# A GNN block on eight cores: dummy products at the start placed two and two around the first products on the adjacency and x, in place of five and one

## The chip, the cores and the metric

The kernel runs on the 8 cores of one Trainium2 chip. Each core has a share of the batch (16 of the 128 graphs) and all the weights, and no core waits for another. The metric is the device time in microseconds of the slowest core; lower is better.

## What is computed

Four graph layers follow each other on x (128 graphs, 128 nodes, 256 features) with one adjacency per graph, each with a residual and a layer norm:

```
x = layernorm(x + GCN(x, adj))            # relu(adj @ (x @ W1) + b1), relu(adj @ (x @ W2) + b2), adj @ (x @ W3) + b3
x = layernorm(x + Hypergraph(x, adj))     # incidence H = (adj != 0); D^-1 H B^-1 H^T (x @ W^T) + b, twice
x = layernorm(x + Attention(x, adj))      # softmax over the nodes of the masked scores' row sums, times v
x = layernorm(x + Diffusion(x, adj))      # transition = adj * exp(leaky_relu(..)), rows normalised; two hops, relu
```

The two things of it that the change touches are the first products of the GCN (adj @ x, then times W1) and the incidence of the hypergraph layer, H = (adj != 0), with the edge sizes B = sum of H.

## The kernel before

A core takes its 16 graphs in 8 pairs. A pair goes through some 40 steps, and the steps of the 8 pairs are interleaved. The order is written out by hand: for each engine there is a table (`PE_PLAN`, `ACT_PLAN`, `DVE_PLAN`, `POOL_PLAN`, `SP_PLAN`) that gives each step of each pair a number, and `in_order` sorts the steps of an engine by that number. Nothing else of the number is used: it is a key for sorting, and each engine issues its steps in that order and waits on semaphores for what a step needs.

Matrix products that need full precision are made as three products of split operands (`mm3`, lines 589 to 592: hi by hi, lo by hi, hi by lo in the kernel before). ScalarE (ACT) makes the hi part, VectorE (DVE) the lo part.

The start of the program on each engine:

- GpSimd (POOL) makes `ident`, a 128x128 identity. TensorE (PE) waits for it and then runs 9 products of `ident` by itself into a bank that nobody reads (line 841, `WARM_UP`), and after them the groups `setup_fill0` to `setup_fill5`, three such products each (line 584, `FILL`). A product of 128x128 in plain float32 shows as two MATMUL records in the trace, so a group has 6 records and the warm-up has 18.
- `k` of pair 0 (line 711) multiplies the incidence `incT` with its weighted copy `incT_w`; DVE makes `incT` and `edge_inv` (lines 1153 and 1159), POOL makes `incT_w` (line 1416) and then its last column (line 1410).
- `ax` of pair 0 (line 653) multiplies x by the adjacency, in two halves with a bank for each. ACT copies each half (`ax_hi`, line 854), DVE makes the lo part (`ax_lo`, line 1112), and `h1` of pair 0 (lines 590 to 592) is the first product by W1, which needs both and the split W1 (`setup_w1`).
- SyncE (SP) issues all transfers, in the order of its table.

The results go through eight PSUM banks that are taken in turn: `take` gives use number n bank n modulo 8 and waits until the reader of use n - 8 is done. A group of dummy products takes one turn, so their number ahead of a step shifts the banks of all that follow.

Of the kernel before, what the change touches and what calls it, by code (L numbers as in the profile page):

```python
# [22 lines left out]
CORES = 8  # L23
WARM_UP = 9
FILL = 3
FILLS = 6
P = 128
G = 2
EPS = 1e-5
# [3 lines left out]


PE_PLAN = {
    "setup_fill5": 4.53,
    "setup_fill3": 5.76,
    "setup_fill4": 7.00,
    "setup_fill1": 7.64,
    "setup_fill2": 8.29,  # L40
    "k": (8.94, 12.42, 22.15, 33.98, 70.96, 82.17, 102.65, 108.98),
    "ax": (9.38, 12.85, 13.72, 17.61, 35.12, 38.26, 48.30, 56.52),
    "setup_fill0": 10.24,
    "h1": (11.01, 15.99, 19.34, 26.47, 39.12, 43.71, 55.11, 69.56),
    "s2": (14.58, 20.74, 24.85, 32.58, 45.11, 52.30, 75.85, 82.61),
    "deg": (17.39, 26.26, 47.38, 64.10, 81.09, 94.06, 113.12, 119.03),
# [64 lines left out]
}  # L111
DVE_PLAN = {
    "setup_w1": 4.98,
    "incidence": (5.58, 8.41, 15.65, 16.00, 30.30, 41.29, 77.68, 99.91),
    "edge_inv": (5.98, 8.81, 16.28, 22.77, 39.01, 52.77, 84.24, 100.31),
    "ax_lo": (10.46, 14.68, 18.23, 24.02, 36.83, 42.63, 51.58, 61.35),
    "setup_w2": 11.43,
    "h1_lo": (13.30, 19.71, 23.02, 29.70, 43.23, 50.30, 64.92, 78.48),
# [1422 lines left out]
```

## Time and profile before

| | us |
|---|---|
| median of 3 runs | 224.43 (224.39 to 224.56) |
| the profiled execution | 224.65 |
| span of its slowest core (core 2) | 222.9 |
| spans of the eight cores | 221.5 to 222.9 |
| TensorE busy on core 2 | 213.4 (96% of the span) |
| VectorE, ScalarE, GpSimd busy | 170.0, 157.7, 127.8 |

A span runs from a core's first to its last instruction; some 1.75 us of the measured time lie around it (224.65 less 222.9). Times in rows are us from the span's start. A row of the timeline that says x18 merges 18 instructions of one kind. Matmuls are pipelined, so the records overlap: two neighbours start 0.11 to 0.22 us apart while each shows 0.28 us or more, and pace is read from starts, not from durations.

### The profile page before, as it was taken

The numbers are of one execution on the slowest core, as the hardware profiler recorded it, in microseconds if no ns is written. First come the engines' busy times: TensorE is split into PE (matmuls) and PEld (weight loads), VectorE is DVE, ScalarE is ACT, GpSimd is POOL, SyncE is SP. The second block draws the span as 40 slices with busy tenths as digits, with TensorE's granted clock in tenths as the row PEclk, the third lists the DMA queues.
The fourth block names the chain that finished last, engine by engine and source line by source line (L and its number), as shares of the span: only waits on it lengthen the run. The fifth ranks groups of instructions, "written<-read, shape, count | busy, mean of one in ns | idle before, by whom it ended". The sixth has DMA issues, their size and how long they took to land.

```text
span 222.9 us, 5344 instructions; the slowest of 8 cores (221.5 to 222.9 us)
## 1 busy us (share of the span) xinstructions
PE 213.4 (96%) x1656; PEld 207.6 (93%) x1656; DVE 170.0 (76%) x531; ACT 157.7 (71%) x374; POOL 127.8 (57%) x236
## 2 busy tenths in 40 slices
PE   7999999999999999999999999999999999999960
PEld 7999979999998999999999999999999999999940
DVE  2155664888687979597888986889979879987984
ACT  3086866899897479795688827888847778877740
POOL 1201373979999859894657548483385335346063
PEclk9999999999999999999999999999999999999996
DMA  3998651301000000000000000000000100201112
GB/s 114 265 274 137 228 143 26 94 3 49 3 0 0 4 0 4 0 0 3 1 0 4 0 0 4 1 3 0 0 3 1 47 4 0 94 6 47 47 50 94
DMA packets 9407, 9.79 MB, mean 44 GB/s; under 512 B 1442, under 2 KB 8100, under 8 KB 9380
## 3 DMA queue, kind: packets, MB, share of 16 engines
q1 hardware_dynamic: 9380, 9.45, 15.0%
q8 instruction: 14, 0.23, 0.5%
q14 instruction: 13, 0.11, 0.2%
HBM read 7.35 MB, written 2.10 MB: 42 GB/s over the span
## 4 chain that ended last, share of the span: by engine, by line
PE 92%; POOL 3%; issue 2%; DVE 1%; ACT 0%; POOLq 0%
PE bank L590 20%; PE bank L592 20%; PE bank L591 20%; PE bank L605 6%; PE bank L752 3%; PE bank L653 3%; PE bank L598 3%; PE bank L821 3%; PE bank L827 3%; PE bank L584 2%; PE bank L841 2%; PE bank L711 2%; PE bank L770 1%; PE bank L628 1%; PE bank L804 1%
## 5 line engine op out<-in xcount | busy, mean ns | idle before, releaser
L884 ACT ACTIVATE x<-x,ln_shift,ln_rstd 128x256 f32<-128x256 f32 x48 | 26.1, 595 | 4.2 <-POOL ln_shift L1429 4.2
L1425 POOL TENSOR_TENSOR ln_rstd<-ln_var_eps,neg_half 128x2 f32<-128x2 f32 x31 | 23.7, 766 | 2.6
L1422 POOL TENSOR_SCALAR ln_var_eps<-ln_mean_var 128x2 f32<-128x2 f32 x31 | 8.0, 257 | 22.9 <-DVE ln_mean_var L1097 21.6
L956 ACT ACTIVATE h_act<-bank,hyp_b_col 128x256 f32<-128x256 f32 x32 | 13.4, 470 | 9.4 <-PE bank L592 5.8
L590 PE MATMUL bank<-w_hop_hi,x3T_hi 128*128 128x256 f32 x64 | 19.1, 299 | 0.0
L590 PE MATMUL bank<-w2c_hi,hT_hi 128*128 128x258 f32 x64 | 19.1, 298 | 0.0
L590 PE MATMUL bank<-kxT_hi,hyp_w1T_hi 128*128 128x256 f32 x64 | 18.6, 290 | 0.0
L591 PE MATMUL bank<-w2c_lo,hT_hi 128*128 128x258 f32 x64 | 18.2, 284 | 0.0
L592 PE MATMUL bank<-w2c_hi,hT_lo 128*128 128x258 f32 x64 | 18.1, 283 | 0.0
L592 PE MATMUL bank<-w_hop_hi,x3T_lo 128*128 128x256 f32 x64 | 18.0, 281 | 0.0
L591 PE MATMUL bank<-w_hop_lo,x3T_hi 128*128 128x256 f32 x64 | 18.0, 281 | 0.0
L591 PE MATMUL bank<-kxT_lo,hyp_w1T_hi 128*128 128x256 f32 x64 | 17.9, 279 | 0.0
L592 PE MATMUL bank<-kxT_hi,hyp_w1T_lo 128*128 128x256 f32 x64 | 17.9, 279 | 0.0
L1091 DVE BATCH_NORM_STATS2 ln_stats<-x 128x6 f32<-128x256 f32 x48 | 17.8, 413 | 0.0
L1458 POOL TENSOR_TENSOR alphaT<-e_exp,adjT 128x256 f32<-128x256 f32 x8 | 6.0, 752 | 20.0 <-ACT e_exp L1022 20.0
L1105 DVE TENSOR_TENSOR hT_lo<-h_act,hT_hi 128x512 fp32r<-128x512 f32 x16 | 13.3, 829 | 2.9 <-ACT hT_hi L854 2.8
L1416 POOL TENSOR_TENSOR incT_w<-incT,edge_inv 128x256 f32<-128x256 f32 x8 | 5.4, 672 | 14.9 <-DVE edge_inv L1159 14.7
L1403 POOL TENSOR_TENSOR adjT_parts_lo<-adjT,adjT_parts_hi 128x256 fp32r<-128x256 f32 x8 | 7.8, 977 | 8.2 <-ACT adjT_parts_hi L854 8.2
L591 PEld LDWEIGHTS bank<-w2c_lo,hT_hi 128*128 128x128 f32 x64 | 12.2, 190 | 0.0
L592 PEld LDWEIGHTS bank<-w2c_hi,hT_lo 128*128 128x128 f32 x64 | 12.2, 190 | 0.0
L591 PEld LDWEIGHTS bank<-w_hop_lo,x3T_hi 128*128 128x128 f32 x64 | 12.1, 189 | 0.1
L590 PEld LDWEIGHTS bank<-w_hop_hi,x3T_hi 128*128 128x128 f32 x64 | 12.1, 188 | 0.1
(191 smaller groups left out, 865.6 us busy)
## 6 DMA issues: line engine op xcount, KB each, us to landing
x_in<-in_x SPq DMA_DIRECT2D x8, 256.0 KB, 4.9
out<-y SPq DMA_DIRECT2D x7, 256.0 KB, 2.2
adjT<-in_adjT SPq DMA_DIRECT2D x8, 128.0 KB, 6.1
x<-in_w SPq DMA_DIRECT2D x3, 256.0 KB, 6.7
qkv<-in_w_hop SPq DMA_DIRECT2D x2, 384.0 KB, 7.2
h_act<-in_hyp_w1T SPq DMA_DIRECT2D x1, 512.0 KB, 7.0
y_pair<-in_hyp_w2T SPq DMA_DIRECT2D x1, 512.0 KB, 11.9
w_qkv_raw<-in_w_qkv SPq DMA_DIRECT2D x1, 384.0 KB, 8.0
```

The source lines that it names most:

```text
L590: mm(dst, lhsT[0], rhs[0], start=start, stop=False)
L591: mm(dst, lhsT[0], rhs[1], start=False, stop=False)
L592: return mm(dst, lhsT[1], rhs[0], start=False, stop=stop)
L598: last = turn(dst[:, at:at + N], src[:, g, c * P:(c + 1) * P], ident[:])
L605: last = mm(dst[:, at:at + N], src[:, g, c * P:(c + 1) * P], mix[:, g, 0:N], start=True, stop=True)
L884: nc.scalar.activation(buf[p][:, g, :], buf[p][:, g, :], ACT.Identity, bias=shift[n][p][:, g:g + 1], scale=rstd[n][p][:, g:g + 1]).then_in ...
L956: last = nc.scalar.activation(h_act[p][:, h, :], bank_of(f"widen{half}", p)[:, i * G * N:(i + 1) * G * N], ACT.Relu, bias=hyp_b1_col[:, h: ...
L1091: v.bn_stats(stats[n][p][:, g, :], src).then_inc(stated[n].sem, 1)
L1105: v.tensor_tensor(dst, src, hi.bitcast(F32), ALU.subtract).then_inc(done.sem, 1 if done.per == 1 or done is hT_lo else 2)
L1403: gp.tensor_tensor(flat(adjT_parts[p][1]), flat(adjTs[p]), flat(adjT_parts[p][0]).bitcast(F32), ALU.subtract).then_inc(adjT_lo.sem, 1)
L1422: gp.tensor_scalar(var_eps[n][p][:], mean_var[n][p][:, :, 1], EPS, None, ALU.add).then_inc(averaged[n].sem, 1)
L1425: gp.tensor_tensor(rstd[n][p][:], var_eps[n][p][:], neg_half[:], ALU.pow).then_inc(rooted[n].sem, 1)
```

## The change

Six groups of dummy products become four, and two of them stand ahead of `k` and `ax` of pair 0 (before: five) and two behind (before: one). On DVE `incidence` and `edge_inv` of pair 0 go ahead of the split of W1, and those of pair 1, whose numbers are changed too, go behind `ax_lo` of pair 0. No other row of any table is changed; three lines are gone from the file, so line numbers after it are lower by 3.

```diff
-FILLS = 6
 PE_PLAN = {
-    "setup_fill5": 4.53,
-    "setup_fill3": 5.76,
-    "setup_fill4": 7.00,
-    "setup_fill1": 7.64,
-    "setup_fill2": 8.29,
-    "k": (8.94, 12.42, ...
-    "ax": (9.38, 12.85, ...
-    "setup_fill0": 10.24,
+    "setup_fill0": 4.50,
+    "setup_fill1": 4.60,
+    "setup_fill2": 5.70,
+    "setup_fill3": 5.80,
+    "k": (5.50, 12.42, ...
+    "ax": (5.60, 12.85, ...
 DVE_PLAN = {
     "setup_w1": 4.98,
-    "incidence": (5.58, 8.41, 15.65, ...
-    "edge_inv": (5.98, 8.81, 16.28, ...
+    "incidence": (4.88, 10.51, 15.65, ...
+    "edge_inv": (4.93, 10.56, 16.28, ...
     "ax_lo": (10.46, 14.68, ...
```

TensorE at the start of the program, before (a product of `ident` by `ident` is a dummy product, L711 is `k`, L653 `ax`, L590 to L592 `h1` of pair 0):

```order
L841 MATMUL bank<-ident 128x128 x9
L584 MATMUL bank<-ident 128x128 x15
L711 MATMUL bank<-incT_w,incT 128x129 x2
L653 MATMUL bank<-adjT,x_in 128x128 x4
L584 MATMUL bank<-ident 128x128 x3
L590 MATMUL bank<-axT_hi,w_hi 128x256
```

And with the change:

```order
L838 MATMUL bank<-ident 128x128 x9
L581 MATMUL bank<-ident 128x128 x6
L708 MATMUL bank<-incT_w,incT 128x129 x2
L650 MATMUL bank<-adjT,x_in 128x128 x4
L581 MATMUL bank<-ident 128x128 x6
L587 MATMUL bank<-axT_hi,w_hi 128x256
```

Ahead of `k` nine products (three groups) are gone, and behind `ax` three have come in; everything from `h1` of pair 0 on stands in the order of before.

DVE at the start of the program, with buffer numbers and the semaphores that each waits for, before (L1153 and L1159 are the incidence and the inverse of its sizes, L1053 splits a weight, L1112 is `ax_lo`):

```order
L1053 TENSOR_TENSOR w1_lo<-x30,w1_hi 128x512 [waits weights_hi]
L1153 TENSOR_SCALAR incT0,edge_size0<-adjT0 128x128 [waits adj_loaded0]
L1153 TENSOR_SCALAR incT0,edge_size0<-adjT0 128x128
L1159 RECIPROCAL edge_inv0<-edge_size0 128x2 [waits inc_made]
L1153 TENSOR_SCALAR incT1,edge_size1<-adjT1 128x128 [waits adj_loaded1]
L1153 TENSOR_SCALAR incT1,edge_size1<-adjT1 128x128
L1159 RECIPROCAL edge_inv1<-edge_size1 128x2 [waits inc_made]
L1112 TENSOR_TENSOR axT0_lo<-bank6,axT0_hi 128x256 [waits ax_hi]
L1112 TENSOR_TENSOR axT0_lo<-bank7,axT0_hi 128x256 [waits ax_hi]
L1053 TENSOR_TENSOR w2_lo<-x31,w2_hi 128x512 [waits weights_hi]
```

And with the change:

```order
L1150 TENSOR_SCALAR incT0,edge_size0<-adjT0 128x128 [waits adj_loaded0]
L1150 TENSOR_SCALAR incT0,edge_size0<-adjT0 128x128
L1156 RECIPROCAL edge_inv0<-edge_size0 128x2 [waits inc_made]
L1050 TENSOR_TENSOR w1_lo<-x30,w1_hi 128x512 [waits weights_hi]
L1109 TENSOR_TENSOR axT0_lo<-bank3,axT0_hi 128x256 [waits ax_hi]
L1109 TENSOR_TENSOR axT0_lo<-bank4,axT0_hi 128x256 [waits ax_hi]
L1150 TENSOR_SCALAR incT1,edge_size1<-adjT1 128x128 [waits adj_loaded1]
L1150 TENSOR_SCALAR incT1,edge_size1<-adjT1 128x128
L1156 RECIPROCAL edge_inv1<-edge_size1 128x2 [waits inc_made]
L1050 TENSOR_TENSOR w2_lo<-x31,w2_hi 128x512 [waits weights_hi]
```

Pair 1's incidence has moved behind both instructions of `ax_lo`, and from the split of W2 on the order is that of before.

`ax` of pairs 1 and 2 on TensorE, before:

```order
L653 MATMUL bank4<-adjT1,x_in1 128x128 [waits x_loaded1,adj_loaded1]
L653 MATMUL bank4<-adjT1,x_in1 128x128 x3
L653 MATMUL bank5<-adjT2,x_in2 128x128 [waits x_loaded2,adj_loaded2,k_sb]
L653 MATMUL bank5<-adjT2,x_in2 128x128 x3
L590 MATMUL bank6<-w2_hi,h1T0_hi 128x256 [waits h1_lo,weights_lo_dve,ax_lo]
```

And with the change:

```order
L650 MATMUL bank2<-adjT1,x_in1 128x128 [waits x_loaded1,adj_loaded1,k_sb]
L650 MATMUL bank2<-adjT1,x_in1 128x128 x3
L650 MATMUL bank3<-adjT2,x_in2 128x128 [waits x_loaded2,adj_loaded2,ax_lo]
L650 MATMUL bank3<-adjT2,x_in2 128x128 x3
L587 MATMUL bank4<-w2_hi,h1T0_hi 128x256 [waits h1_lo,weights_lo_dve,ax_lo]
```

With two turns fewer taken ahead of them, `ax` of pair 1 has the bank of `k` of pair 0 and waits for its copy (`k_sb`), which in the kernel before `ax` of pair 2 did.

## Rows read from the trace of the kernel before

**Rows 1.** The spans and mean granted TensorE clock of cores 2 and 5.

```profile
core 2: 222.9 us, clock 0.992
core 5: 221.5 us, clock 0.989
```

**Rows 2.** The page's chain that ended last, by engine.

```profile
PE 92%; POOL 3%; issue 2%; DVE 1%; ACT 0%; POOLq 0%
```

**Rows 3.** What TensorE waited for, core 2: us in total, times, longest.

```profile
PE bank L827 <- DVE hop L1295: 1.0, 1, 1.0
```

**Rows 4.** Timeline of TensorE, core 2: start, us, engine, line, operation, count [idle].

```profile
1.53 4.21 PE L841 MATMUL bank<-ident 128*128 128x128 f32 x18 [1.53 <-POOL neg_half L1362]
5.53 4.57 PE L584 MATMUL bank<-ident 128*128 128x128 f32 x30
9.94 0.61 PE L711 MATMUL bank<-incT_w,incT 128*128 128x129 f32 x4
10.39 1.06 PE L653 MATMUL bank<-adjT,x_in 128*128 128x128 f32 x8
11.28 0.83 PE L584 MATMUL bank<-ident 128*128 128x128 f32 x6
12.02 0.35 PE L590 MATMUL bank<-axT_hi,w_hi 128*128 128x256 f32 x1
12.21 0.28 PE L591 MATMUL bank<-axT_lo,w_hi 128*128 128x256 f32 x1
...
13.54 0.61 PE L711 MATMUL bank<-incT_w,incT 128*128 128x129 f32 x4
```

**Rows 5.** The same timeline of core 5.

```profile
1.52 3.82 PE L841 MATMUL bank<-ident 128*128 128x128 f32 x18 [1.52 <-POOL neg_half L1362]
5.18 3.51 PE L584 MATMUL bank<-ident 128*128 128x128 f32 x30
...
10.61 0.36 PE L590 MATMUL bank<-axT_hi,w_hi 128*128 128x256 f32 x1
```

**Rows 6.** Timeline of TensorE, core 2, where two products with `ident` precede L590.

```profile
66.50 0.38 PE L777 MATMUL bank<-ident,deg_inv 128*128 128x128 f32 x2
66.64 0.36 PE L590 MATMUL bank<-kxT_hi,hyp_w1T_hi 128*128 128x256 f32 x1
66.84 0.28 PE L591 MATMUL bank<-kxT_lo,hyp_w1T_hi 128*128 128x256 f32 x1
```

**Rows 7.** Timeline of TensorE's weight loads, core 2.

```profile
11.99 0.19 PEld L590 LDWEIGHTS bank<-axT_hi,w_hi 128*128 128x128 f32 x1
...
13.42 0.54 PEld L711 LDWEIGHTS bank<-incT_w,incT 128*128 128x128 f32 x4
```

**Rows 8.** Timeline of DVE, core 2.

```profile
7.88 0.28 DVE L1153 TENSOR_SCALAR_CACHE_REDUCE incT<-adjT 128x128 f32<-128x128 f32 x1 [2.22 <-DMA adjT<-in_adjT]
...
8.41 0.17 DVE L1159 RECIPROCAL edge_inv<-edge_size 128x2 f32<-128x2 f32 x1
11.45 0.87 DVE L1112 TENSOR_TENSOR axT_lo<-bank,axT_hi 128x256 fp32r<-128x256 f32 x2 [2.87 <-ACT axT_hi L854]
```

**Rows 9.** Timeline of POOL, core 2.

```profile
6.36 0.19 POOL L1410 COPY incT_w<-adjT 128x2 f32<-128x2 f32 x1
8.66 0.62 POOL L1416 TENSOR_TENSOR incT_w<-incT,edge_inv 128x256 f32<-128x256 f32 x1 [2.11 <-DVE edge_inv L1159]
9.22 0.19 POOL L1410 COPY incT_w<-adjT 128x2 f32<-128x2 f32 x1
```

**Rows 10.** Timeline of ACT, core 2: the copy of `k` of pair 0.

```profile
12.28 0.38 ACT L854 ACTIVATE kdeg<-bank 128x258 f32<-128x258 f32 x1
```

**Rows 11.** DMA issue of 1.6 to 2.1 us, core 2: KB, us to landing.

```profile
x_in<-in_x SPq DMA_DIRECT2D x1, 256.0 KB, 5.6
```

**Rows 12.** Stretches of TensorE, core 2: length, busy (records), granted clock, DMA share, GB/s.

```profile
217.00:219.00 2.00, 0.00 (x0) 1.00 0.46 157
219.00:221.00 2.00, 0.00 (x0) 0.59 0.24 80
```

More of the change, by code:

```diff
@@ L35 @@
 PE_PLAN = {
-    "setup_fill5": 4.53,
-    "setup_fill3": 5.76,
-    "setup_fill4": 7.00,
-    "setup_fill1": 7.64,
-    "setup_fill2": 8.29,
-    "k": (8.94, 12.42, 22.15, 33.98, 70.96, 82.17, 102.65, 108.98),
-    "ax": (9.38, 12.85, 13.72, 17.61, 35.12, 38.26, 48.30, 56.52),
-    "setup_fill0": 10.24,
[6 rows of a table added]
     "h1": (11.01, 15.99, 19.34, 26.47, 39.12, 43.71, 55.11, 69.56),
@@ L113 @@
     "setup_w1": 4.98,
-    "incidence": (5.58, 8.41, 15.65, 16.00, 30.30, 41.29, 77.68, 99.91),
-    "edge_inv": (5.98, 8.81, 16.28, 22.77, 39.01, 52.77, 84.24, 100.31),
+    "incidence": (4.88, 10.51, 15.65, 16.00, 30.30, 41.29, 77.68, 99.91),
+    "edge_inv": (4.93, 10.56, 16.28, 22.77, 39.01, 52.77, 84.24, 100.31),
     "ax_lo": (10.46, 14.68, 18.23, 24.02, 36.83, 42.63, 51.58, 61.35),
```

2 rows, old and new, of the table PE_PLAN are left out of this document.

## Prediction, made before the changed kernel ran

> **What bounds the kernel.** I read the chain that ended last, then what TensorE waited for, then its timeline at the start, which is all that the change touches. The chain lies on TensorE for 92% of the span [rows 2], and after it starts at 1.53 us its longest wait for another engine is 1.0 us, for the last pair's `hop` [rows 3]. In the first 14 us it shows no idle time after 1.53 [rows 4]: 18 warm-up records, 30 dummy records, `k`, `ax`, 6 dummy records, `h1`. Those dummy records compute nothing, yet stand in the queue of the engine that bounds the kernel. So the question is whether what follows could start earlier, and whether a start made earlier reaches the end.
>
> The second is answered by comparing two cores of the same execution. `h1` of pair 0 starts at 12.02 us on core 2 [rows 4] and at 10.61 on core 5 [rows 5], 1.41 apart, and their spans are 222.9 and 221.5 [rows 1], 1.4 apart. Core 5's work is the same; only its dummy products ran faster. So the whole remainder, 210.9 us on both, follows `h1` rigidly, and no transfer that lands at a fixed time holds it even when `h1` starts 1.4 us earlier.
>
> Why core 5 is ahead is seen in the pace of the records. Core 2's warm-up takes 5.53 - 1.53 = 4.00 us for 18 records, 0.222 us each [rows 4]. Its last 6 dummy records stand in step with `ax`, whose 8 records take 11.28 - 10.39 = 0.89 us, 0.111 us each. The pace doubles, as from 1.2 to 2.4 GHz, though the clock column says 1.00 in both. Of core 2's 30 dummy records, which take 9.94 - 5.53 = 4.41 us, a at 0.222 and 30 - a at 0.111 gives a = 9.7: the pace doubles after about record 28, at some 7.7 us. On core 5 the warm-up takes 5.18 - 1.52 = 3.66 us [rows 5], so the doubling falls at about record 15, near 4.9 us. The slowest core is the one whose clock rises last.
>
> **The change part by part.** *Dummy products ahead.* Three groups go, 18 records. With 30 records left ahead of `k`, core 2 still sees the doubling at record 28, so all 18 are at the fast pace: 18 x 0.1117 = 2.01 us. `k` then starts at 9.94 - 2.01 = 7.93 and `ax` at 8.38. Their inputs must be there: `incT_w` of pair 0 is complete at 6.36 + 0.19 = 6.55 [rows 9], and no later when its incidence goes ahead of W1's split on DVE; x of pair 0, issued at 1.63, lands after 5.6 us, at 7.23 [rows 11]. So neither waits on core 2; x has 1.15 us in hand. On a core like core 5 `ax` would come at about 7.0 and may wait a few tenths for x, but that core is 1.4 us ahead and sets nothing.
>
> *Dummy products behind.* One group more, 6 x 0.1117 = 0.67 us, against which stands a stall that it covers. In the kernel before, the last of the six records starts at 11.28 + 0.83 - 0.275 = 11.84 and the second product of `h1` at 12.21 [rows 4], 0.37 later. Where an `ident` record precedes such a product with nothing to wait for, the same two steps take 66.84 - (66.50 + 0.38 - 0.275) = 0.235 us [rows 6]. The difference, 0.14 us, is a wait for `ax_lo`: its first half is done at about 11.45 + 0.43 = 11.88 [rows 8], and the weight load of `h1` is at 11.99 [rows 7]. The wait hangs on `ax`, not on a fixed time. With twelve records behind `ax`, TensorE comes 0.67 us later against `ax`, so `ax_lo` is 0.53 us early and the 0.14 goes. That is also what the two groups behind are worth: with one, the stall would stay; the second costs 0.67 to save 0.14, so the gain lies ahead of `k`.
>
> *Sum for TensorE:* -2.01 + 0.67 - 0.14 = -1.48 us; `h1` of pair 0 starts near 10.5, and its second product at 10.73 in place of 12.21.
>
> *Pair 1's incidence, the one wait that could take the gain's place.* Counted from the start T of `ax`: `ax_lo` ends at T + 12.32 - 10.39 = T + 1.93 [rows 4, 8]. Behind it now stand the two incidence instructions and the reciprocal, 8.58 - 7.88 = 0.70 us [rows 8]; then POOL's two, from 8.66 to 9.41, 0.75 us, with 0.08 between the engines [rows 9]. That gives T + 3.46, and 0.05 to 0.13 more until TensorE sees it (`ax_lo` at 11.88 to the load at 11.99). TensorE wants `k` of pair 1 at 13.42 - 10.39 = T + 3.03 before [rows 7], and 0.53 later now, T + 3.56. So the input comes between 0.05 early and 0.03 late. I take zero. At the other end, if the reordered instructions cost double their 0.70 us, `k` of pair 1 is 0.7 us late, and behind it on TensorE's queue stand `ax` of pairs 1 and 2 and everything else. Below nothing it can't go: before, that input lay ready from 9.41 on, four microseconds early. The split of W2, next on DVE, is one instruction, under the 0.87 of `ax_lo`'s two, so it ends by T + 3.5; `s2` needs it first, behind `k` of pair 1 and the 16 records of two `ax`, past T + 3.56 + 20 x 0.1117 = T + 5.8. It costs nothing.
>
> *Banks.* `ax` of pair 1 now waits for the copy of `k` of pair 0, on ACT at 12.28 before with its end at 12.66 [rows 10]; it moves ahead with `ax` to about 11.3 at the latest where TensorE asks at about 12.5, so it costs nothing.
>
> Sum against the profiled execution's own time: 224.65 - 1.48 = 223.17. That execution is 0.22 above the median of the runs, so for the median: 224.43 - 1.48 = **222.95 us**, 0.66% less.
>
> A rule that speaks against the change: the Trainium skill, page "TensorE: Matmul & The Clock Gate", section "HAM oscillation — how this bites in real kernels", says that a TensorE left waiting for transfers is throttled back to half rate and must warm up again. This trace agrees that the clock falls when work ends: granted clock 0.59 in the stretch from 219 to 221, after 1.00 with no product at all from 217 to 219 [rows 12]. By the rule a long wait of `ax` for x would cost; by the rows a wait of tenths does not.
>
> **The rivals.** *A wait at `k` of pair 1* takes part of the gain: the estimate above has no slack. With 0.3 to 0.7 us late the time is 223.25 to 223.65. For it: four dependent steps over three engines, whose spans on POOL are rough. Against it: every term is from rows of the same instructions.
>
> *The gain is lost later:* the last hop waits for DVE for 1.0 us [rows 3], so another path runs close by. If it were tied to a fixed time, half of the gain would go, 223.7. Against it stands core 5, where the remainder is as long though 1.4 us earlier.
>
> *The removed products are replaced by a wait for x.* If x of pair 0 landed at 9.7 us in place of 7.23, `ax` would start hardly earlier, and the time would be 224.3. The landing is 5.6 us after the issue and would need 8.
>
> *Slower: the clock does not rise, or falls back.* If `ax` waits while the clock is still low or just up, the engine may have to earn the fast pace anew. On core 2 that took from 1.53 to 7.7, some 6.2 us at half pace; a second such stretch costs 3.1 us, net 224.43 - 1.48 + 3.1 = 226.05. It decides from 2.96 us of added half-pace time on, where the cost of half of it meets the gain. Against it: 2 us with no product at the end left the granted clock at 1.00 [rows 12], and core 2 needs no wait before `h1`.
>
> **How the numbers follow.** Forecast as worked out, within 0.2 us: 0.72. Wait at `k` of pair 1: 0.13. Half lost later: 0.06. Wait for x: 0.04. Clock: 0.05. A median of this kernel can be told from no change at about 0.2%, 0.45 us; the first three cases lie beyond it, so faster has 0.91, the fourth is the same, 0.04, the last slower, 0.05. The range goes from 222.6 (the clock rising as early on all cores as on the middle ones, 0.3 better) to 223.6 (nearly all of the wait at `k` of pair 1).
>
> **What would show it.** Right: on the slowest core 30 dummy records before `k`, `k` near 7.9, `ax` near 8.4, twelve dummy records, the first product of `h1` near 10.5 with no excess gap, and a span less that start of 210.9 still. The wait at `k` of pair 1 would show as a gap ahead of its weight load, with `incT_w` ending within 0.1 us of it. Wrong: `ax` waiting for x on a slow core, records at 0.222 us pace behind `h1`, or a remainder longer than 210.9.

## The result: 223.63 us, 0.32% less, and the profile after

| | before | after |
|---|---|---|
| median, both on one chip | 224.48 us (20 runs) | 223.63 us (20 runs, 223.11 to 224.62) |
| ratio | | 0.9968 (95%: 0.9958 to 0.9977) |
| span of the slowest core, median | 222.7 (the 23 runs beside experiment 1) | 221.5 (those 20 runs) |
| time less that span, median | 1.8 (the same 23 runs) | 2.10 (1.75 to 2.92) |
| the profiled execution | 224.65, span 222.9 | 223.45, span 221.7 |

The forecast was 222.95 us, a gain of 1.48. The gain is 0.85. The last two rows of medians tell where the rest is: the spans fell by 1.2 and not by 1.48, and the part of the time that lies around the spans, which I had taken as fixed, grew by 0.3. Four slow executions of 246 to 253 us, one each among the 20 of the kernel before and in experiments 3, 5 and 9, are counted in the numbers of runs and medians but left out of the ratios and spans.

The page's chain of the kernel after, and its line of the instruction queue (packets, MB, share), which matters below:

```profile
span 221.7 us, 5320 instructions; the slowest of 8 cores (220.4 to 221.7 us)
...
q8 instruction: 14, 0.23, 0.4%
...
PE 92%; POOL 3%; issue 2%; DVE 1%; ACT 0%; POOLq 0%
```

TensorE's share is 92% as before [rows 2]. The profiled execution was one of the short ones, 1.75 us above its slowest span. The timeline of TensorE on core 7, the slowest, with the columns of [rows 4]:

```profile
1.52 4.21 PE L838 MATMUL bank<-ident 128*128 128x128 f32 x18 [1.52 <-POOL neg_half L1359]
5.52 2.52 PE L581 MATMUL bank<-ident 128*128 128x128 f32 x12
7.88 0.61 PE L708 MATMUL bank<-incT_w,incT 128*128 128x129 f32 x4
8.32 1.06 PE L650 MATMUL bank<-adjT,x_in 128*128 128x128 f32 x8
9.22 1.50 PE L581 MATMUL bank<-ident 128*128 128x128 f32 x12
10.47 0.36 PE L587 MATMUL bank<-axT_hi,w_hi 128*128 128x256 f32 x1
10.68 0.28 PE L588 MATMUL bank<-axT_lo,w_hi 128*128 128x256 f32 x1
...
11.86 0.28 PE L589 MATMUL bank<-axT_hi,w_lo 128*128 128x256 f32 x1
12.20 0.68 PE L708 MATMUL bank<-incT_w,incT 128*128 128x129 f32 x4
```

Up to `h1` this is the forecast: `k` at 7.88 (7.93 foretold), `ax` at 8.32 (8.38), the second product of `h1` at 10.68 (10.73). The last dummy record starts at 9.22 + 1.50 - 0.275 = 10.445, 0.235 ahead of that second product, where before it was 0.37; so the stall of before is gone. TensorE does not wait for x on this core; on core 6, which is 0.9 us ahead in its span, it waits 0.27. The weight loads of TensorE on core 7 show what is not in the forecast, an idle 0.24 us ahead of `k` of pair 1:

```profile
12.17 0.52 PEld L708 LDWEIGHTS bank<-incT_w,incT 128*128 128x128 f32 x4 [0.24 <-POOL incT_w L1413]
```

Who was late is seen on DVE and POOL of the same core. DVE:

```profile
5.16 0.67 DVE L1050 TENSOR_TENSOR w_lo<-x,w_hi 128x512 fp32r<-128x512 f32 x1
...
9.39 0.87 DVE L1109 TENSOR_TENSOR axT_lo<-bank,axT_hi 128x256 fp32r<-128x256 f32 x2 [3.56 <-ACT axT_hi L851]
10.18 0.28 DVE L1150 TENSOR_SCALAR_CACHE_REDUCE incT<-adjT 128x128 f32<-128x128 f32 x1
...
10.70 0.17 DVE L1156 RECIPROCAL edge_inv<-edge_size 128x2 f32<-128x2 f32 x1
10.78 0.67 DVE L1050 TENSOR_TENSOR w_lo<-x,w_hi 128x512 fp32r<-128x512 f32 x1
```

And POOL:

```profile
5.38 0.91 POOL L1413 TENSOR_TENSOR incT_w<-incT,edge_inv 128x256 f32<-128x256 f32 x1 [3.65 <-DVE edge_inv L1156]
6.25 0.18 POOL L1407 COPY incT_w<-adjT 128x2 f32<-128x2 f32 x1
10.95 0.98 POOL L1413 TENSOR_TENSOR incT_w<-incT,edge_inv 128x256 f32<-128x256 f32 x1 [4.52 <-DVE edge_inv L1156]
11.87 0.18 POOL L1407 COPY incT_w<-adjT 128x2 f32<-128x2 f32 x1
```

POOL's product took 0.62 us before [rows 9] and takes 0.98 for pair 1 and 0.91 for pair 0. Both times DVE splits a weight beside it (L1050, 0.67 us, two inputs in SBUF). The Trainium skill, page "SBUF — State Buffer", section "SBUF: two separate sides", says that DVE with two SBUF inputs and GpSimd take a shared pair of ports as an exclusive lock, for the whole instruction. The rows agree roughly: for pair 1, DVE's split ends at 11.45, 0.50 after POOL's start, and POOL ends 0.48 after that; for pair 0 it ends at 5.83 and POOL 0.46 later. So POOL's product ends about 0.47 after DVE's, and not its full 0.62. That it is the ports is the page's reading; what the runs show is that the product is slow beside the split and not otherwise (experiments 2, 3 and 6).

After `h1` the remainder is 221.7 - 10.47 = 211.2 us, 0.3 more than the 210.9 of before. The gap is 0.24 of it. The rest is in `k` of pair 1 itself: from its start to that of `ax` it takes 0.52 (12.20 to 12.72), where `k` of pair 0 takes 0.44.

### The profile page after: what moved, and what is told of

Its sections match the earlier page's. It is cut to its first block, busy times and chain, and to the rows that moved or that the text cites. A ratio compares the mean times of both kernels' runs of the same rounds, so it can differ in the third digit from the quotient of the medians.

```text
span 221.7 us, 5320 instructions; the slowest of 8 cores (220.4 to 221.7 us)
## 1 busy us (share of the span) xinstructions
PE 212.2 (96%) x1644; PEld 206.3 (93%) x1644; DVE 169.0 (76%) x531; ACT 157.8 (71%) x374; POOL 128.4 (58%) x236
## 4 chain that ended last, share of the span: by engine, by line
PE 92%; POOL 3%; issue 2%; DVE 1%; ACT 0%; POOLq 0%
PE bank L587 20%; PE bank L589 20%; PE bank L588 20%; PE bank L602 6%; PE bank L749 3%; PE bank L650 3%; PE bank L595 3%; PE bank L818 3%; PE bank L824 3%; PE bank L838 2%; PE bank L708 2%; PE bank L581 2%; PE bank L767 1%; PE bank L625 1%; PE bank L801 1%
## 5 line engine op out<-in xcount | busy, mean ns | idle before, releaser
L1413 POOL TENSOR_TENSOR incT_w<-incT,edge_inv 128x256 f32<-128x256 f32 x8 | 6.0, 752 | 13.0 <-DVE edge_inv L1156 13.0
L1395 POOL TENSOR_TENSOR x<-x_in,b_b_rows 128x512 f32<-128x512 f32 x8 | 11.6, 1454 | 1.4 <-PE bank L602 0.7
```

The source lines that it names most:

```text
L1395: gp.tensor_tensor(x1[p][:], x_in[p][:], both(b3_row), ALU.add).then_inc(x_b3_made.sem, 1)
```

## The experiments

Two theories of the missing 0.6 us stood at the start. **A:** the gap at `k` of pair 1 is all that is missing. **B:** in some executions something else at the start, such as x landing late, costs more. All edits are against the kernel after where nothing else is said, and every ratio is against the kernel before on the same chip. Experiments 1 to 4, 5 to 8 and 9 to 11 ran on three different chips; from one of these groups to another the ratios are to be compared, not the medians.

**1. The kernel after once more**, for the spread.

> The changed kernel once more, beside the runs of before on the same chip. Its profiled execution had h1 of pair 0 at 10.47 us and a gap of 0.22 us ahead of k of pair 1, and a time of 223.45, 1.75 above its slowest span, while the median of 20 runs is 223.63 and single ones reach 224.6. Theory A (the gap at k of pair 1 is all that is missing): times between 223.1 and 223.5, ratio 0.9945 to 0.995. Theory B (in some executions something else at the start, such as x landing late, costs up to another 1 us): times scatter from 223.1 to 224.6 and the ratio is near 0.997; before scatters by 0.3 only.

Measured: 224.16 us (223.41 to 224.83, 12 runs), ratio 0.9983 (0.9974 to 0.9992). The program is that of the first measurement, and yet the two intervals of the ratio only just meet. The spread is the one that B expects, but most of it lies where neither theory looked. Two things vary. Time less the slowest span is 1.81 to 2.91 and over 1.95 in 9 of the 12; the kernel before, beside it, shows 1.74 to 1.83 in 23 runs. And in two of the 12 the slowest span is long, 223.0 and 222.1, where the 20 first runs show at most 221.7. The profiled execution was the 223.0 one; what made the 222.1 was not read. Its slowest core, core 3, on TensorE:

```profile
7.76 0.61 PE L708 MATMUL bank<-incT_w,incT 128*128 128x129 f32 x4
9.66 1.13 PE L650 MATMUL bank<-adjT,x_in 128*128 128x128 f32 x8 [1.28 <-DMA x_in<-in_x]
10.62 1.50 PE L581 MATMUL bank<-ident 128*128 128x128 f32 x12
11.88 0.37 PE L587 MATMUL bank<-axT_hi,w_hi 128*128 128x256 f32 x1
```

and its issue of pair 0's x (KB, us to landing):

```profile
x_in<-in_x SPq DMA_DIRECT2D x1, 256.0 KB, 7.9
```

x landed 7.9 us after its issue at 1.63, not 5.6 [rows 11], and `ax` waited 1.28 us. So the rival that I gave 0.04, "would need 8", happens, in a few executions. The pace behind the wait is unbroken: twelve records of `ident` in 1.26 us, 0.105 each. A wait of 1.3 us did not cost the pace.

**2. Pair 1's incidence back ahead of `ax_lo` on DVE**, to take the gap away.

```diff
-    "incidence": (4.88, 10.51, ...
-    "edge_inv": (4.93, 10.56, ...
+    "incidence": (4.88, 8.41, ...
+    "edge_inv": (4.93, 8.81, ...
```

> The changed kernel with pair 1's incidence and its inverse back ahead of ax_lo of pair 0 on DVE, pair 0's left where the change put it. Theory A: the gap of 0.22 us ahead of k of pair 1 goes, the span falls by 0.22 on every core, and the times by as much. POOL's product for incT_w of pair 1 then doesn't lie beside the split of W2 and takes 0.62 us, not 0.98. Theory B: the gap goes as well, but the scatter of the times stays.

Measured: 223.82 us (12 runs), ratio 0.9968 (0.9955 to 0.9981), against 0.9983 of experiment 1. The gap is gone, POOL's product for pair 1 takes 0.61 to 0.62 on all eight cores, and the median of the slowest spans is 221.3 against 221.6: that much is A. The spread stays, up to 224.97, as B expects, but it isn't mainly x: time less that span is over 1.95 in 11 of 12, up to 2.87. What happens there shows in the packets of the DMA queues after 221 us. Core 1 of this kernel, whose span is 221.1:

```profile
DMA packets 1, 0.02 MB, mean 3 GB/s; under 512 B 0, under 2 KB 0, under 8 KB 0
...
q8 instruction: 1, 0.02, 1.6%
```

The same stretch, 221 to 226 us, on core 2 of the kernel before, the last 128 KB of output and nothing else:

```profile
DMA packets 144, 0.13 MB, mean 26 GB/s; under 512 B 16, under 2 KB 144, under 8 KB 144
...
q1 hardware_dynamic: 144, 0.13, 7.8%
```

Both kernels have 14 packets of 16 KB per core in the instruction queue q8. Before, the last one starts between 210 and 217 us, inside the work; here, on cores 1, 5 and 7, it starts 1.7 us after the core's last instruction. That made a third theory. **C:** with 24 instructions fewer in TensorE's queue (six products, each of two weight loads and two multiplications) the last block of instructions is asked for after the end, and the execution ends later for it.

**3. The new DVE order alone, in the kernel before.**

> The kernel before with the new DVE order alone. TensorE asks for k of pair 1 at T + 3.03 (T: start of ax of pair 0); incT_w of pair 1 is ready at T + 3.46 by the prediction's sum, at T + 3.8 if POOL's product takes 0.98 us beside the split of W2. Theory A: a gap of 0.5 (by the first) or 0.8 us (by the second) ahead of k of pair 1, and a time of 0.5 to 0.8 us above before. If DVE's order doesn't matter: no difference. The scatter should be that of before under both theories, as k and ax come at their old times.

Measured: 225.42 us (5 runs), ratio 1.0037 (1.0024 to 1.005): slower by 0.8 to 0.9, as the expectation has it for a product of 0.98. What TensorE waited for on core 1 (total, times, longest), and POOL's product there:

```profile
PE bank L711 <- POOL incT_w L1410: 0.6, 1, 0.6
```

```profile
12.77 0.98 POOL L1416 TENSOR_TENSOR incT_w<-incT,edge_inv 128x256 f32<-128x256 f32 x1 [7.04 <-DVE edge_inv L1159]
```

The same 0.98, with DVE's split of W2 at 12.60 beside it. With only one group behind `ax` TensorE comes 0.67 earlier against `ax`, and the whole lateness shows. `k` of pair 1 starts 0.86 behind the last product of `h1` (13.16 to 14.02), a step that takes 0.11 undisturbed (11.88 to 11.99 in experiment 6), so some 0.75 us are lost ahead of it:

```profile
13.16 0.28 PE L592 MATMUL bank<-axT_hi,w_lo 128*128 128x256 f32 x1
14.02 0.68 PE L711 MATMUL bank<-incT_w,incT 128*128 128x129 f32 x4 [0.58 <-POOL incT_w L1410]
```

Time less span stays at 1.80 to 1.84: TensorE's instructions are as many as before.

**4. Two groups ahead and one behind**, with pair 1's incidence back.

```diff
     "setup_fill2": 5.70,
-    "setup_fill3": 5.80,
```

> Two groups of dummy products ahead, one behind in place of two, pair 1's incidence back ahead of ax_lo. The prediction's sum: against e2 the second group behind costs 0.67 and covers a stall of 0.14, so this should be 0.53 us faster than e2, with h1 of pair 0 near 9.95 us on the slowest core and an excess of 0.14 between the last dummy record and h1's second product. Theory B: as much faster in the lowest times, with the scatter of e2.

Measured: 223.25 us (6 runs), ratio 0.9941 (0.9927 to 0.9955), 0.57 below experiment 2. A group is 0.67 of TensorE; the second group behind `ax` buys back only about the 0.14 of the stall, as forecast. Time less span is over 1.95 in 5 of 6. In the profiled execution the slowest core, core 0, waited for x again, which landed 6.7 us after its issue:

```profile
8.50 1.13 PE L649 MATMUL bank<-adjT,x_in 128*128 128x128 f32 x8 [0.96 <-DMA x_in<-in_x]
```

**5. The instructions given back where they cost nothing**: two groups of dummy products as TensorE's last work, behind the last hop, while the other engines finish.

```diff
 PE_PLAN = {
+    "setup_fill5": 211.5,
+    "setup_fill6": 211.6,
```

> The changed kernel with two groups of dummy products more as TensorE's last work, behind the last hop, where nothing waits for it. What has to be explained: with fewer dummy products the measured time lies 1.8 to 2.9 us above the slowest span, before it is always 1.75 to 1.83; where it is more, the last packet of the instruction queue q8 (16 KB) starts at 221.9 to 223.0 us, after the core's last work, and not at 211 to 217. Theory C (fetch of TensorE's instructions: taking 24 instructions out near the start moved the last fetch behind the last product, where the end of the program waits for it): with 24 instructions back at the tail every last fetch comes before the end of the last core's work, time less slowest span is 1.75 to 1.85 in every run, the median is 223.2 to 223.5. Theory B (x landing late in some executions): the difference of 1.8 to 2.9 stays, since it was never part of the fetch. Theory A (only the gap at k of pair 1): no difference from the changed kernel.

Measured: 223.40 us (5 runs, from 223.22), ratio 0.9951 (0.9938 to 0.9963). Time less span is 1.77 to 1.82, and each core's last instruction packet is back at 212 to 216 us. The spans are as they were (median 221.55). This is what C foretold, and neither A nor B. The ratio alone would not carry it: it lies below that of experiment 1, but its interval meets that of the first measurement. Experiments 2 and 6, which differ by the tail alone, have intervals that don't meet: adding useless work made the kernel faster.

**6. Experiments 2 and 5 together**: the forecast's kernel, without the two things that the forecast missed.

> As e5, with pair 1's incidence back ahead of ax_lo of pair 0. Theories A and C together: 0.22 us below e5, and at 222.95 to 223.15 about the time that the prediction's sum gives; a few executions above it, where x lands after 8.3 us on a core.

Measured: 222.84 us (222.74 to 223.10, 5 runs), ratio 0.9932 (0.992 to 0.9944), a little under the 222.95 to 223.15 expected. The forecast was 222.95 on 224.43, which is 0.9934. POOL on core 2, where DVE is idle from 8.73 to 9.40:

```profile
8.81 0.61 POOL L1415 TENSOR_TENSOR incT_w<-incT,edge_inv 128x256 f32<-128x256 f32 x1 [2.71 <-DVE edge_inv L1158]
9.37 0.19 POOL L1409 COPY incT_w<-adjT 128x2 f32<-128x2 f32 x1
```

0.61 us, where pair 0's product, beside the split of W1, still takes 0.92 on this core: the product is slow only beside DVE's split. And TensorE on that core passes from `h1` to `k` of pair 1 without a gap, at 11.99 where it was 12.20:

```profile
11.88 0.28 PE L591 MATMUL bank<-axT_hi,w_lo 128*128 128x256 f32 x1
11.99 0.61 PE L710 MATMUL bank<-incT_w,incT 128*128 128x129 f32 x4
```

**7. Experiment 6 with one group behind and a third at the tail.**

```diff
-    "setup_fill3": 5.80,
+    "setup_fill7": 211.7,
```

> Two groups ahead, one behind, pair 1's incidence back, three groups at TensorE's tail. If all three causes are right: 0.53 us below e6, near 222.5, and the fastest version so far; time less slowest span 1.75 to 1.85.

Measured: 222.67 us (222.60 to 223.29, 6 runs), ratio 0.9927 (0.9915 to 0.9939). That is 0.17 below experiment 6 where 0.53 was expected, and the two intervals overlap. The median of the slowest spans fell from 221.1 to 220.8. The start does give the whole 0.5 on the core whose pace doubles last (core 0 here, core 2 in experiment 6): `k` of pair 1 is at 11.45 against 11.99, and the spans of these two cores are 220.8 and 221.3. Why the medians fell by less is not shown. The stall itself is there, on core 0:

```profile
9.21 0.83 PE L583 MATMUL bank<-ident 128*128 128x128 f32 x6
9.96 0.36 PE L589 MATMUL bank<-axT_hi,w_hi 128*128 128x256 f32 x1
10.15 0.28 PE L590 MATMUL bank<-axT_lo,w_hi 128*128 128x256 f32 x1
```

From the start of the last dummy record, 9.21 + 0.83 - 0.275 = 9.765, to the second product of `h1` it takes 0.385 with one group behind and 0.235 with two (the kernel after, core 7): the stall is 0.15.

**8. The other way round, for theory C**: the kernel before, with 12 of its 15 products ahead made as 6 of double width, so that the time of TensorE's start stays and 24 instructions go. This is the one experiment on the fetch that leaves the gain out.

```diff
+                if name in ("setup_fill3", "setup_fill1"):
+                    return
+                if name in ("setup_fill5", "setup_fill4"):
+                    for _ in range(FILL):
+                        mm(bank[:, 0:2 * P].rearrange("p (r n) -> p r n", r=2), ident[:],
+                           ident[:].unsqueeze(1).broadcast_to([P, 2, P]), start=True, stop=True)
+                    return
```

> The kernel before with 12 of its 15 dummy products ahead made as 6 of double width: the same time on TensorE, 24 instructions fewer, k and ax at their old times, DVE as before. Theory C: spans as before (slowest 222.3 to 222.9), but in most executions a last packet of q8 after 222 us on some core, and time less slowest span of 1.8 to 2.9: a median of 224.6 to 225.5, slower than before although no work was added or moved. Theories A and B: no difference from before.

Measured: 224.78 us (223.98 to 225.28, 12 runs), ratio 1.0016 (1.0003 to 1.0029). The slowest spans are those of before (median 222.6 and 222.7), but time less span is over 1.95 in 7 of 12, up to 2.83. Core 1, 221 to 226 us:

```profile
DMA packets 1, 0.02 MB, mean 3 GB/s; under 512 B 0, under 2 KB 0, under 8 KB 0
...
q8 instruction: 1, 0.02, 1.1%
```

This profiled execution is not one of the long ones: its time is 1.74 above its slowest span, 222.4 on core 2, and core 1, which alone has the late packet, ends 1.1 us before that. So a late packet can hide behind a slower core. Over all profiled executions the two go together: where a late packet falls on the slowest core or within 0.2 us of it (experiments 2 and 4), time less span is 2.53 and 2.49; in the nine without any late packet it is 1.75 to 1.91; and in experiments 1 and 8, where the late packets are on cores at least 1.1 us ahead of the slowest, it is 1.83 and 1.74. The late packets, eleven in these traces, start 1.65 to 2.1 us after the last instruction of their core. So the number of instructions alone, with nothing moved in time, brings the late packet and the longer time. With experiments 5 and 6, theory C is shown from both sides. The Trainium skill, page "Runtime: NRT & Kernel Launch", section "Instruction fetch mechanics", has the engines' instruction memories refilled in 16 KiB blocks of 256 instructions over a DMA queue of the sequencer's own; the 16 KB packets of q8 agree. That the block in question is TensorE's is inferred from the edit, not read from the trace.

**9. x of pair 0 issued later**, at 2.65 in place of 1.63, in experiment 6, to price a late x.

```diff
-    "load": (1.70, 3.20, ...
+    "load": (2.80, 3.20, ...
```

> As e6 (two groups ahead and behind, pair 1's incidence back, two groups at the tail), with the load of x of pair 0 issued behind the adjacency of pair 1 and W2, two places later, at 2.65 us in place of 1.63. Theory B (x's landing is the cover that the five groups gave and two no longer give): x lands about 1 us later, at 8 to 9.5 us, ax of pair 0 waits on the slow cores too, and the time is 0.3 to 1 us above e6, with more scatter. If x had cover to spare, nothing changes.

Measured: 224.58 us (11 runs), ratio 1.0005 (0.9996 to 1.0014): by the ratios 1.6 above experiment 6, more than the 0.3 to 1 expected. Six of eight cores waited for x, 0.8 to 2.1 us. Core 4, with its issue of x:

```profile
7.44 0.61 PE L710 MATMUL bank<-incT_w,incT 128*128 128x129 f32 x4
9.87 1.13 PE L652 MATMUL bank<-adjT,x_in 128*128 128x128 f32 x8 [1.82 <-DMA x_in<-in_x]
10.83 1.50 PE L583 MATMUL bank<-ident 128*128 128x128 f32 x12
```

```profile
x_in<-in_x SPq DMA_DIRECT2D x1, 256.0 KB, 7.1
```

1.0 us later in issue made a landing at 9.75 here, 2.5 later than [rows 11] has it. x has little cover: `ax` stands directly behind `k`, and what it loses the span loses (`h1` at 12.09, and 210.9 after it, is the span of 223.0). This is what B is worth: it costs in the executions in which x is late. The twelve records behind the wait run at 0.105 us again, on cores 1 and 6 too, where the wait was 2.1 us. All these waits came after the pace had doubled; a wait ahead of the doubling was not made long in any run.

**10. W1 loaded later, to give x the queue**, in experiment 7.

```diff
-    "setup_w1": 0.70,
+    "setup_w1": 1.80,
```

> As e7 (two ahead, one behind, pair 1's incidence back, three groups at the tail), with W1 issued behind the adjacency and x of pair 0, so that these two start 0.4 us earlier. Theory B: x lands earlier and fewer cores wait for it; the slowest cores of a usual execution don't change, so the median is within 0.1 us of e7 and the executions above it are fewer. If W1 lands after 8.3 us, its split on ACT stands ahead of ax_hi and h1 waits: up to 0.5 us slower.

Measured: 222.71 us (5 runs), ratio 0.9919 (0.9905 to 0.9932), the same as experiment 7 within both intervals. x, now issued at 1.22, landed 3.4 to 5.3 us later and no core waited for it. The price is W1: its split on DVE starts at 7.2 to 7.9, and stands ahead of pair 1's incidence and `ax_lo`, so that `h1` waited 0.2 to 0.9 us for `ax_lo` on five cores, none of them the slowest. Five runs can't tell whether the rare late x is gone for good.

**11. One group ahead and one behind**, the fourth at the tail, in experiment 7.

```diff
-    "setup_fill1": 4.60,
+    "setup_fill8": 211.8,
```

> As e7 with one group ahead in place of two. 24 dummy records end at 6.86 us, before the pace doubles on the slowest cores (7.7 us); TensorE's work up to h1 is 6 records shorter, 0.67 us at the fast pace. If nothing else is late: h1 near 9.3 us and 0.67 us below e7. Theory B: x lands at 6.5 to 8 us and ax waits on some core in most executions, so only 0.1 to 0.5 us is left. The prediction's clock rival: a wait of TensorE ahead of the rise keeps the slow pace on for microseconds, and the time goes up by 1 us or more.

Measured: **222.02 us** (221.76 to 222.38, 4 runs), ratio 0.9893 (0.988 to 0.9907), 0.7 to 0.8 below experiment 7 by the ratios, where 0.67 was expected if nothing else is late, and the best of all. By the clock rival it should have been slower by 1 us or more if the dummy records end before the pace doubles. On core 4 they do: from `k` of pair 0 to `ax` it takes 0.83 there, and 0.44 to 0.45 at the fast pace. Yet `ax` ran at the fast pace on all eight cores. Core 0 of it, the second slowest:

```profile
5.53 1.38 PE L583 MATMUL bank<-ident 128*128 128x128 f32 x6
6.74 0.61 PE L710 MATMUL bank<-incT_w,incT 128*128 128x129 f32 x4
7.19 1.06 PE L652 MATMUL bank<-adjT,x_in 128*128 128x128 f32 x8
8.08 0.83 PE L583 MATMUL bank<-ident 128*128 128x128 f32 x6
9.55 0.35 PE L589 MATMUL bank<-axT_hi,w_hi 128*128 128x256 f32 x1 [0.63 <-DVE axT_lo L1111]
```

DVE on that core tells why `h1` waits 0.63 here:

```profile
8.38 0.28 DVE L1152 TENSOR_SCALAR_CACHE_REDUCE incT<-adjT 128x128 f32<-128x128 f32 x1 [2.67 <-DMA adjT<-in_adjT]
...
9.00 0.73 DVE L1111 TENSOR_TENSOR axT_lo<-bank,axT_hi 128x256 fp32r<-128x256 f32 x2
```

Pair 1's adjacency lands at 8.38, and its incidence, which stands ahead of `ax_lo` in this version, holds `ax_lo` up. On core 7, the slowest, `k` of pair 0 waits 0.78 for `incT_w` and `ax` 0.2 for x. So on the two slowest cores the start is now bound by transfers and the incidence, no longer by dummy products alone; on cores 1, 2, 3, 4 and 6 the profile lists no such wait. At this depth the order of the change, with pair 1's incidence behind `ax_lo`, may have a merit that it did not have with two groups; that was not tried.

## Why the prediction was wrong, point by point

The forecast was 222.95, with a range from 222.6 to 223.6, and the median is 223.63. The direction and TensorE's own part held; three terms around it did not.

- **The sum for TensorE (-2.01 + 0.67 - 0.14): right.** The second product of `h1` came at 10.68 against 10.73. The covered stall is 0.15 in the rows of experiment 7; the medians agree from experiment 2 to 4 (0.57 for a group of 0.67), but from 6 to 7 they show only 0.17. What follows `h1` is rigid: the remainder is 211.2, which is 210.9 and what `k` of pair 1 lost. With both missed terms taken away, experiment 6 gives 0.9932 against the forecast's 0.9934.
- **"Pair 1's incidence, the one wait that could take the gain's place": the term that was mis-sized.** It took POOL's two instructions at 0.75 us from [rows 9] and came to "between 0.05 early and 0.03 late. I take zero". POOL's product measured 0.98 in place of 0.62, since the edit put it beside DVE's split of W2, and 0.24 us were lost ahead of `k` on core 7, and 0.08 in it. Experiments 2 and 6 against 1 and 5 show it gone with the old place. The paragraph named W2's split as next on DVE and asked only whether it would be late itself, not what it does to POOL beside it. The rival of a wait at `k` of pair 1 is thus what happened in part, at the lower edge of its price.
- **"So for the median: 224.43 - 1.48": the step that failed.** It took the 1.75 us around the span for fixed. They are 2.10 in the median and up to 2.92, because with 24 instructions fewer on TensorE the last instruction fetch comes behind the end on some cores. Experiments 5 and 8 show it, adding 24 and taking away 24. In the first runs this miss is 0.3 us, as large as that of the spans; in experiments 1 and 2 it is 0.7 (2.5 in place of 1.8).
- **"x has 1.15 us in hand": too sure.** It came from one landing, 5.6 us, where core 0 of the same execution had 6.0. One of 7.9 occurs in experiment 1 and one of 6.7 in experiment 4, each on the slowest core. In the first 20 executions no slowest span is above 221.7. So x did not move the first median; it widens the spread. How often x is late on a core that sets the time is not known from so few traces.
- **The clock rival: refuted** as to a wait of 1.3 to 2.1 us after the pace has doubled (experiments 1 and 9), and as to 24 records ahead of `k` in place of 30 (experiment 11). A long wait ahead of the doubling is open.
- **Half of the gain lost later: refuted.** The hop's wait is 1.0 us still, and the spans follow `h1`.

Open is why the late fetch falls on some cores and some executions and not on all; and what exactly in it keeps the execution from ending.

## What to carry to other kernels

Before taking an instruction off one engine as free, look at what runs beside the instructions that the new order brings together: a price read where GpSimd was alone is not its price beside a two-input operation of DVE. Take the time around the span as a term of its own, with its spread over many runs, and compare instruction fetches near the end when the number of instructions changes; here a few useless products behind the last useful one gave back 0.3 to 0.8 us, by the ratios of experiments 4 and 7, 1 and 5, and 2 and 6. A slack against a transfer at the start has to be read as a range over cores and executions, not from one row.

## What was not expected of the hardware

- The last 16 KB packet of the instruction queue, when it starts after a core's last instruction (at 221.8 to 223.4 us, against 210 to 218 otherwise), comes with a time up to 1.1 us longer outside the spans (2.9 against 1.8), unless a slower core hides it.
- GpSimd's product of 128x256 took 0.61 to 0.62 us with DVE idle and 0.91 to 0.98 beside DVE's 128x512 split.
- The same 256 KB load, issued at the same place 1.6 us into the program, landed 3.4 to 7.9 us later, by core and execution; issued at 1.22, ahead of W1, 3.4 to 5.3 in the one execution that was traced.
- TensorE kept its fast pace (twelve records in 1.26 us) through waits of up to 2.1 us, all after the pace had doubled.
